# One line of 28 chunks in the last stage, the loads ahead of the constants, and head norms on column groups

## The diff under test

- The constants are made inside the first stage's block. SyncE raises the seven semaphores of the x loads, issues these loads, and only then raises its others and loads the weights. Each engine raises the semaphores that it signals itself, in all three stages.
- A chunk's four sums of squares (two of q, two of k) go to four groups of 32 columns of one bank, with a constant that has 32 columns, and one maximum is taken for the chunk.
- The third stage is one unrolled line of 28 chunks, in which the second layer of a chunk runs nine steps behind its projection. A norm is taken one step ahead of its chunk, the group norm has two sets of tiles, its averages go to spare columns of the bank of the scores, and the transposes of a chunk run in its second-layer step. The attention's low parts move from VectorE to GpSimd.

```diff
+                for s in x_loaded:
                     sp.sem_inc(s, START)
...
                 for c in range(NC):
                     load_x(0, c)
-                    if c == 0:
-                        sp.dma_start(w[:], w_qkv.rearrange("(h p) n -> p h n", p=P)).then_inc(w_loaded, 16)
+                for s in sems["SP"]:
+                    if s not in x_loaded:
+                        sp.sem_inc(s, START)
+                sp.dma_start(w[:], w_qkv.rearrange("(h p) n -> p h n", p=P)).then_inc(w_loaded, 16)
...
-                def head_norms(b, i):
-                    pe.wait_ge(squared, START + NQ * b + i + 1)
-                    pe.wait_ge(max_taken, START + NQ * b + i)
-                    nc.tensor.matmul(bank_n[:, 0:CW], k["head_sum_bf"][:], square[:, i % SR, :],
-                                     start=True, stop=True).then_inc(summed, 1)
+                def head_norms(b, c):
+                    pe.wait_ge(squared, START + NQ * b + 4 * (c + 1))
+                    pe.wait_ge(max_taken, START + NC * b + c)
+                    for j in range(4):
+                        last = nc.tensor.matmul(bank_n[j * HD:(j + 1) * HD, 0:CW], k["head_of_32_bf"][:],
+                                                square[:, (4 * c + j) % SR, :], start=True, stop=True)
+                    last.then_inc(summed, 1)
...
+    N = NC * B
+    BEHIND = NC + 2
+    AR, YR, HR = 3, 14, 3
...
+                for s in range(N + BEHIND + 1):          # TensorE
+                    back = s - BEHIND
+                    b = after_last(s, 2)
+                    if b is not None:
+                        pe.wait_ge(sig_done, START + max(0, back))
+                        gn[b % 2].average_spread(pe, b // 2)
+                    if s == BEHIND:
+                        pe.wait_ge(w_split, START + 4)
+                    if 0 <= back < N:
+                        f_g_h(back)
+                        if b is not None:
+                            pe.wait_ge(gn[b % 2].var_done, START + 2 * (b // 2) + 2)
+                        scores(back)
+                    if 0 < back <= N:
+                        weighted_h(back - 1)
+                    b = after_last(s, 1)
+                    if b is not None:
+                        pe.wait_ge(sig_done, START + max(0, back + 1))
+                        gn[b % 2].average_means(pe, b // 2)
+                    if s < N:
+                        project(s)
+                    if 0 <= back < N:
+                        transposes(back)
...
+                def split_att(n):                         # GpSimd
+                    pool.wait_ge(att_split_high, START + n + 1)
+                    nc.gpsimd.tensor_tensor(att_low[:, n % AR], att[:, n % AR], att_high[:, n % AR].bitcast(F32),
+                                            ALU.subtract).then_inc(att_split, 1)
...
+                for s in range(N + BEHIND + 1):          # VectorE
+                    back = s - BEHIND
+                    b = after_last(s, 2)
+                    if b is not None:
+                        gn[b % 2].variance(dve, b // 2)
+                    b = after_last(s, 1)
+                    if b is not None:
+                        gn[b % 2].aggregate(dve, b // 2)
+                    if 0 <= back < N:
+                        h_rows(back)
+                    if 0 <= back + 1 < N:
+                        norm(back + 1)
+                    if 0 < back <= N:
+                        results(back - 1)
+                    if b is not None:
+                        gn[b % 2].spread(dve, b // 2)
+                    if 0 <= back + 1 < N:
+                        split_yn(back + 1)
+                    if s < N:
+                        add_residual(s)
```

More of the change, by code:

```diff
@@ L89, in build_consts @@
     )
[L90 to L121, removed]
@@ L122, in build_consts, with make_consts, step, blocks @@
-    return k
+    k["made"] = ctx.enter_context(nc.semaphore("consts_made"))
+    return k
+def make_consts(nc, k, pool):
+    made = k["made"]
+    count = 0
+    def step(ins):
+        nonlocal count
+        ins.then_inc(made, 1)
+        count += 1
+        pool.wait_ge(made, count)
+    def blocks(t, value, rows, width):
+        n = t.shape[1] // width
+        v = t[:].rearrange("p (n w) -> p n w", w=width)
+        step(nc.gpsimd.memset(t[:], value))
+        step(nc.gpsimd.affine_select(out=v, in_=v, compare_op=ALU.is_ge, fill=0.0, base=0,
+                                     pattern=[[-rows, n], [0, width]], channel_multiplier=1))
+        step(nc.gpsimd.affine_select(out=v, in_=v, compare_op=ALU.is_ge, fill=0.0, base=rows - 1,
+                                     pattern=[[rows, n], [0, width]], channel_multiplier=-1))
+    step(nc.gpsimd.memset(k["ident"][:], 0.0))
+    step(nc.gpsimd.affine_select(out=k["ident"][:], in_=k["ident"][:], compare_op=ALU.not_equal, fill=1.0,
+                                 base=0, pattern=[[-1, P]], channel_multiplier=1))
+    blocks(k["group_avg"], 1.0 / GSIZE, GSIZE, GSIZE)
+    step(nc.gpsimd.memset(k["minus_half"][:], -0.5))
+    blocks(k["head_of_32"], 1.0, HD, HD // HG)
+    step(nc.gpsimd.tensor_copy(k["head_of_32_bf"][:], k["head_of_32"][:]))
+    blocks(k["row_mask"], 1.0, SIDE, SIDE)
+    step(nc.gpsimd.memset(k["ones"][:], 1.0))
+    step(nc.gpsimd.memset(k["ones_last"][:], 0.0))
+    step(nc.gpsimd.memset(k["ones_last"][0:KLAST], 1.0))
@@ L126 @@
+IDENT_MADE, AVERAGE_MADE, HEADS_MADE = 2, 5, 10
 START = 1
@@ L241, in part_a @@
     PR = 2 * NC
-    SR = 4
+    SR = 5
     XR = 2
@@ L247, in sb, with sem @@
             return ctx.enter_context(nc.sbuf_tensor("a_" + name, shape, dt))
[L249 to L253, removed]
+        sems = dict(SP=[], PE=[], ACT=[], DVE=[], POOL=[])
+        def sem(name, by="SP"):
+            sems[by].append(ctx.enter_context(nc.semaphore("a_" + name)))
+            return sems[by][-1]
         bank = [ctx.enter_context(nc.psum_tensor(f"a_bank{i}", [P, 512], F32)) for i in range(8)]
@@ L338, in _ @@
             def _(pe):
+                for s in sems["PE"]:
+                    pe.sem_inc(s, START)
                 def transposes(b, c):
@@ L410, in _ @@
                 pe.wait_ge(end_dve, START + 2)
-                nc.tensor.matmul(bank_q[0][:, 0:G * B], k["head_sum"][:], kmean2[:], start=True, stop=True) \
-                    .then_inc(end_pe, 1)
+                for g in range(G):
+                    last = nc.tensor.matmul(bank_q[0][g * HD:(g + 1) * HD, 0:B], k["head_of_32"][:],
+                                            kmean2[:, g * B:(g + 1) * B], start=True, stop=True)
+                last.then_inc(end_pe, 1)
             @block.scalar
             def _(act):
+                for s in sems["ACT"]:
+                    act.sem_inc(s, START)
                 def evacuate_x(b, c):
@@ L479, in _ @@
                 evacuate_v(B - 1, False)
+                act.wait_ge(image_max, START + B)
+                nc.scalar.copy(k_norms[:], k["norm_max"][G * HD:P, 0:B, 0]).then_inc(end_act, 1)
             @block.gpsimd
             def _(pool):
+                for s in sems["POOL"]:
+                    pool.sem_inc(s, START)
                 def split_x(b):
@@ L505, in _ @@
             def _(dve):
+                for s in sems["DVE"]:
+                    dve.sem_inc(s, START)
                 v = nc.vector
@@ L537, in low_parts @@
                             norm(b, i // 4 + 2)
-                        if i >= 3:
-                            take_max(b, i - 3)
+                        if i % 4 == 2 and i > 4:
+                            take_max(b, i // 4 - 1)
                         dve.wait_ge(q_high, START + NQ * b + i + 1)
@@ L543, in low_parts @@
                                                op1=ALU.subtract).then_inc(q_low, 1)
[L544 to L548, removed]
+                    take_max(b, NC - 1)
+                    dve.wait_ge(max_taken, START + NC * (b + 1))
+                    v.reduce_max(k["norm_max"][:, at(b), :], chunk_max[:], AX.X).then_inc(image_max, 1)
                 def values(b, more):
@@ L628, in sb, with sem @@
             return ctx.enter_context(nc.sbuf_tensor("b_" + name, shape, dt))
[L630 to L634, removed]
+        sems = dict(SP=[], PE=[], ACT=[], DVE=[], POOL=[])
+        def sem(name, by="SP"):
+            sems[by].append(ctx.enter_context(nc.semaphore("b_" + name)))
+            return sems[by][-1]
         scores = ctx.enter_context(nc.psum_tensor("b_scores", [P, SINGLE + 1, 512], F32))
@@ L822, in _ @@
             def _(sp):
-                for s in sems:
+                for s in sems["SP"]:
                     sp.sem_inc(s, START)
@@ L1097, in before @@
-        def before(c, slots):
-            return max(0, c - slots + 1)
-        def slot_users(c):
-            return max(0, c - 1)
+        att_loaded = [sem(f"att_loaded{i}") for i in range(AR)]
+        x_loaded = [sem(f"x_loaded{i}") for i in range(YR)]
+        z_stored = [sem(f"z_stored{i}") for i in range(2)]
```

(206 more changed lines are left out.)

345 lines of the change are left out of this document (121 added, 224 removed).

## The computation

```python
# layer 0: attention over all 3136 tokens of an image, 8 heads of 32
qkv = einsum('bhwc,cd->bhwd', gn(x), w_qkv)
attn = softmax(einsum('bnqd,bnkd->bnqk', q * scale, k * scale))
x = x + einsum('bhwc,cd->bhwd', einsum('bnqk,bnkd->bnqd', attn, v), w_proj)
# layer 1: attention with a sigmoid inside each row of 56 tokens
f, g, h = gn(x) @ Wf + bf, gn(x) @ Wg + bg, gn(x) @ Wh + bh
x = x + einsum('bhij,bhjo->bhio', sigmoid(einsum('bhik,bhjk->bhij', f, g)), h)
# gn: 32 groups of 8 channels, mean and variance over a whole image
```

## Where the time went without the edit

| | |
|---|---|
| time, median of 3 | 3250.56 us (3250.35 to 3253.38) |
| the profiled execution: time, span | 3251.02 us, 3248.3 us |
| busy share of the span | TensorE 95%, VectorE 89%, ScalarE 84%, GpSimd 9% |
| mean granted TensorE clock | 0.987 |
| weighted values of the attention, four heads on different column groups | 11,200 matmuls, 551 ns mean of one, 1343.3 us busy |
| maximum of a head norm on VectorE | 112, 623 ns each |
| a chunk on VectorE in the last stage: half a result, low part of the norm, low part of the attention | 0.70 us, 1.10 us, 1.09 us |
| first projection of the last stage, its first second-layer matmul | 2909.57 us, 2945.70 us |

### One profiled run, no edit

The page is one execution under the profiler, slowest core; times in us unless marked ns, Lnnn a source line. Parts: engine busy times, 40 slices in busy tenths (PEclk is TensorE's granted clock), DMA queues, the critical chain, the costliest instruction groups (busy, mean ns, idle before and its releaser), DMA issues. The chain is left out here.

```text
span 3248.3 us, 78672 instructions
## 1 busy us (share of the span) xinstructions
PE 3099.2 (95%) x32842; PEld 1470.3 (45%) x32842; DVE 2894.9 (89%) x2167; ACT 2744.3 (84%) x3450; POOL 306.1 (9%) x475
## 2 busy tenths in 40 slices
PE   6998999999999999999999999999999999968998
PEld 5887333333333333333333333333333333337777
DVE  6886899999999999999999999999999999977665
ACT  4554899999999999999999999999999999954443
POOL 2112000000000000000000000000000000000011
PEclk9999999999999999999999999999999999989999
DMA  7886300020012002100200020002000000023332
GB/s 256 302 301 263 138 25 25 19 82 22 25 32 69 23 24 62 47 16 22 84 26 16 25 82 25 25 16 82 25 25 18 23 22 25 19 89 109 119 119 63
DMA packets 130968, 226.22 MB, mean 70 GB/s; under 512 B 16852, under 2 KB 113552, under 8 KB 129616
## 3 DMA queue, kind: packets, MB, share of 16 engines
q1 hardware_dynamic: 118320, 207.68, 18.9%
q0 software_dynamic: 12320, 13.83, 1.9%
HBM read 117.64 MB, written 103.81 MB: 68 GB/s over the span
## 5 line engine op out<-in xcount | busy, mean ns | idle before, releaser
L904 ACT ACTIVATE b_prob<-b_scores 128x448 f32<-128x448 f32 (+1 forms) x2800 | 2386.6, 918 | 86.5 <-PE b_scores L747 86.5
L794 DVE TENSOR_TENSOR b_part<-b_part,b_prob 128x1792 f32<-128x1792 f32 x1120 | 2183.0, 2014 | 117.5 <-ACT b_prob L904 111.8
L757 PE MATMUL b_out<-b_prob,b_v_st 128*32 128x448 f32 x11200 | 1343.3, 551 | 35.6 <-ACT b_att L800 35.4
L747 PE MATMUL b_scores<-b_q_st,b_k_st 32*128 32x448 f32 x16800 | 1235.4, 395 | 11.6 <-DMA b_k_st<-k_scratch 10.1
L747 PEld LDWEIGHTS b_scores<-b_q_st,b_k_st 32*128 32x128 f32 x16800 | 693.4, 183 | 1053.7 <-ACT b_prob L904 921.0
L757 PEld LDWEIGHTS b_out<-b_prob,b_v_st 128*32 128x32 f32 x11200 | 230.6, 108 | 472.1 <-issue 411.6
L790 DVE TENSOR_TENSOR b_part<-b_prob 128x1792 f32<-128x1792 f32 x112 | 224.6, 2021 | 16.6 <-ACT b_prob L904 16.6
L1009 POOL DMA_DIRECT2D sums_scratch<-b_sums x55 | 32.4, 590 | 1179.8 <-ACT b_sums L805 1179.8
L1014 POOL DMA_DIRECT2D inv_scratch<-b_inv_few x55 | 30.2, 549 | 963.1 <-DVE b_inv_few L956 942.2
L1019 POOL DMA_DIRECT2D b_inv<-inv_scratch x220 | 109.2, 502 | 92.0 <-DMA inv_scratch<-b_inv_few 84.8
L1285 ACT COPY c_y_nat<-c_bank 112x512 f32<-112x512 f32 x56 | 30.4, 589 | 92.7 <-PE c_bank L1189 92.7
(11 more groups left out here) (130 smaller groups left out, 2148.9 us busy)
## 6 DMA issues: line engine op xcount, KB each, us to landing
q_scratch<-a_parts SPq DMA_DIRECT2D x56, 448.0 KB, 7.8
k_scratch<-a_parts SPq DMA_DIRECT2D x56, 448.0 KB, 7.7
b_q_st<-q_scratch SPq DMA_DIRECT2D x56, 448.0 KB, 3.9
a_x_in<-in_x SPq DMA_DIRECT2D x28, 448.0 KB, 8.8
xT_scratch<-a_xT SPq DMA_DIRECT2D x4, 3136.0 KB, 10.4
att_scratch<-b_att SPq DMA_DIRECT2D x56, 224.0 KB, 2.0
c_att<-att_scratch SPq DMA_DIRECT2D x28, 448.0 KB, 5.2
c_yT<-xT_scratch SPq DMA_DIRECT2D x28, 448.0 KB, 5.7
```

What stands on the lines that cost most here:

```text
L747: last = nc.tensor.matmul(scores[:, bank_of(side, h), 0:CW], k_st[g][ks][rows, cols], q_st[rows, slot, qs, :], start=n == 0, stop=n == len ...
L757: last = nc.tensor.matmul(out_ps[h * HD:(h + 1) * HD, 0:CW], v_st[g][:, kt, h * HD:(h + 1) * HD], prob[:, ring, h, :], start=kt == 0, stop ...
L794: nc.vector.tensor_tensor(out, out, prob[:, ring(kt)], ALU.add).then_inc(added, 1)
L904: nc.scalar.activation(prob[0:m, n % RING, to, :], scores[0:m, of, 0:CW], ACT.Exp, bias=-SHIFT) \
```

## A guess before measuring

TensorE was taken to bound both stages the change touches. Start 11, first-stage body 13, last stage 24 and fewer increments 1 sum to 49 us faster: 3201 us, range 3184 to 3220.

## On the chip

Faster: a run takes 1.4% less time than it did.

| | before | after |
|---|---|---|
| time, median (4 runs each) | 3251.97 us | 3207.22 us (3206.44 to 3210.54) |
| ratio | | 0.9864, 95% interval 0.9847 to 0.9882 |
| span of the profiled execution | 3248.3 us | 3205.2 us |
| mean granted TensorE clock | 0.987 | 0.989 |

A forecast was written before the change was run, and what follows sets the result against it.

The forecast's parts named there:

- The last stage: Last stage: one line of chunks recovers most of 33 us and some 3 at the first image, less 11 at the drain; net 24.
- three changes of image: Last stage: a change takes 31.4 us where two chunks take 20.4, so 11 lost, three times; most of 33 us recovered.
- a drain in which chunks no longer overlap a projection: End of the last stage: nine chunks wait on VectorE and hold transposes, about 1.2 us each, 11 us given back.
- The start: First stage: first load no longer waits for constants and some fifty increments, x no longer queues behind weights; 11 us gained.
- Ahead of the last stage's first load: Stages two and three: fewer semaphore increments before their loads, 1 to 2 us gained, counted as 1 in the sum.
- The body of the first stage: First stage: 21 of 28 head-norm matmuls per image go if four column groups share time; 17 us, counted as 13.
- The first image of the last stage: Last stage: the line of chunks gains some 3 us at the first image.
- What holds the body of the first stage back: First stage: transfers, already at a share of 1.05, may hold some matmul savings back, so 13 us counted instead of 17.
- The maxima off the path: First stage: the 84 maxima an image that leave VectorE were off the path; no gain counted for them.

## Afterwards

### Why the prediction was right, and which of its terms were off

The forecast was 3201 us, 49 us faster, with a range of 3184 to 3220; the measured time is 3207.2, 44.7 us faster. The main cause is that TensorE no longer stops or does needless work on a path that it sets. The three parts and the number that shows each:

- **The last stage, 18.8 us.** With the line of chunks alone in the old kernel, the time fell from 3252.2 to 3233.4 us. The forecast read three changes of image, each 11 us longer than the two chunks in it, and a drain in which chunks no longer overlap a projection. Both came. The first two changes now cost 0.4 us each. The third, into the image whose chunks have no projection beside them, had cost 13.6 us (27.4 from chunk 6 to chunk 1, where two such chunks take 13.8) and costs 0.7. A chunk of the drain takes 8.9 us: the 6.9 of the second layer, 0.9 of transposes and 1.1 of waiting. Over nine chunks the waiting alone is about 10 us, near the 11 that were forecast for waiting and transposes; the transposes lay elsewhere before. The stage by stretches, from the traces: first load to first second-layer matmul 42.6 us before and 44.1 after; from there to the scores of the second chunk 15.2 in both; to the last scores 277.9 and 256.6; to the end 9.5 and 10.8.
- **The start, 10 to 12 us.** The forecast said 11. The first projection moved from 39.5 to 27.8 us, and with the old start put back into the changed kernel the time rose by 10.1 us. About 2.7 us of this part are semaphore increments: 54 of them, 0.058 us apart, stood ahead of the old kernel's first load, and seven stand there now. Ahead of the last stage's first load there are 21 instead of 45, which fits the 1.4 us by which the stretch from the attention's first load to that one got shorter; the forecast had 1 to 2.
- **The body of the first stage, 11.5 us.** The forecast said that 21 of 28 head-norm matmuls an image go if four column groups share their time. They do: four took 0.30 us and a further group of four 0.19, about one matmul's time (0.20). From the first q to the first v matmul the four images took 157.3 us together instead of 167.9. With each group issued three times the kernel took 10.1 us more and these stretches 7.1 more, of the 10.6 that the further groups take, so TensorE sets these chunks for the most part. With 16 more maxima an image inside the loop over the chunks it took 3206.1 us, no more than without them, so the relief of VectorE is not what pays. The Trainium skill, in "TensorE: Matmul & The Clock Gate", section "Part 3: Packing small matmuls — row/col tiling", says that matmuls whose outputs lie at different groups of 32 partitions run at the same time; the trace agrees, with 0.19 us for a further group of four.

The steps that missed:

- **The first image of the last stage: forecast 3 us gained, measured 1.6 lost.** This is the term that was mis-sized, and most of the distance from 24 to 18.5 us in this stage. From the first load to the first second-layer matmul it takes 44.1 us instead of 42.6, and in five other traces with the same line of chunks 43.7 to 45.9. The nine projections do overlap the group norm's chain, and the last statistics of image 0 come 4.9 us earlier after the first load, but the chain from their end to the first second-layer matmul grew from 8.1 to 14.5 us. The timeline of the changed kernel along it, and the window of the projection between the two averages (length, PE, PEld, DVE, ACT, POOL, clock, DMA share, GB/s):

```profile
2908.05 2.04 DVE L1390 TENSOR_TENSOR c_w_low<-c_w_all,c_w_high 128x640 fp32r<-128x640 f32 x1
...
2910.02 0.53 DVE L193 BATCH_NORM_AGGREGATE c_moments<-c_chunk_stats 128x2 f32<-128x42 f32 x2
...
2910.70 0.35 PE L198 MATMUL c_bank<-c_moments,group_avg 128*128 128x2 f32 x2 [4.29 <-DVE c_moments L193]
...
2911.28 0.77 DVE L207 TENSOR_TENSOR c_off<-c_moments,c_mean 128x2 f32<-128x2 f32 x1
...
2912.29 0.16 DVE L212 TENSOR_TENSOR c_var<-c_spread,c_moments 128x2 f32<-128x2 f32 x1
...
2914.99 0.28 PE L217 MATMUL c_bank<-c_var,group_avg 128*128 128x2 f32 x2
...
2916.79 0.14 DVE L222 TENSOR_SCALAR c_spread<-c_bank 128x2 f32<-128x2 f32 x1
...
2917.73 2.07 POOL L1361 TENSOR_TENSOR c_att_low<-c_att,c_att_high 128x896 fp32r<-128x896 f32 x1
2917.79 2.69 DVE L1411 TENSOR_SCALAR c_yn<-c_y,c_mean,c_rstd 128x448 f32<-128x448 f32 x2 [0.85 <-POOL c_rstd L227]
...
2922.67 0.61 PE L240 MATMUL c_bank<-c_yn_high,c_w_high 128*64 128x448 f32 x1 [4.87 <-issue]
```

```profile
2910.91:2914.31 3.40, 3.40 (x12) 3.01 (x12) 1.88 (x5) 0.94 (x1) 1.13 (x1) 0.52 0.99 331
```

  The low part of the second layer's weights stands ahead of the aggregate in VectorE's order and takes 2.0 us of the chain, and the offset behind it takes 0.77; both ran beside GpSimd's low parts, and with those back on VectorE the same two took 0.80 and 0.16. The second average waits 2.5 us on TensorE behind a whole projection (variance at 2912.45, average at 2914.99). TensorE had been idle for 4.3 us ahead of the first average, and most of that projection ran at the lower of the clock's two levels: the granted clock was 0.52, and nine steps from matmul to matmul took 3.4 us, where 0.20 us each is usual. The result of the average then waits 1.5 us on VectorE, which has a chunk's residual and statistics first. And the first pair of norms takes 2.7 us instead of the 0.9 that a pair takes alone, since it starts with GpSimd's low part. GpSimd also makes the first projection of the stage later: 8.2 us after the first load, 6.4 before. No run took these waits away one by one. With the attention's low parts put back on VectorE the first projection came 6.4 us after the first load again, but the first second-layer matmul 46.0 us after it instead of 44.1, and the time was 3206.0 us.
- **The end: not forecast, 1.3 us lost.** From the last scores to the end the changed kernel takes 10.8 us, the old one 9.5, since the transposes of the last chunk and their evacuation now lie there.
- **What holds the body of the first stage back.** The forecast took 17 us by counting matmuls and came down to 13 for the transfers. The body gained 11.5, but the traces show no wait of an engine for a store there. A chunk went from 5.83 or 5.93 to 5.55 us: the group of four costs 0.30 rather than 0.20 us in the place where it stands, and in three of the four images TensorE waits 0.2 to 0.3 us a chunk for ScalarE's last square ahead of it (the group starts 0.13 us after the square's end each time). That the number was near is luck; the reason given for it was not what the trace shows. The same first stage took 270.4 us in another trace, where it began 1.9 us later, so 2 or 3 us between single traces decide nothing.
- **The maxima off the path: right for those inside the loop over the chunks, not for those behind it.** The forecast took 84 maxima an image off VectorE; that is the number for all four images, 21 each. Five further maxima an image behind the loop's last item cost 14.9 us in all, 0.75 each, as the evacuation of the values waits behind them on VectorE. The change itself went from three there to one; the stretches behind the loop are only 0.8 us shorter over the four images, so this is a small part of its gain.

### What to carry to other kernels

Where a norm over a whole image stands between two products, run the second far enough behind the first that the norm of one image lies under full chunks of the others: that turned stops of 11 us into 0.4 us each, at the price of a drain that overlaps no projection. Sums with few output rows belong together in one bank on different column groups, which gives back TensorE's time and lets one reduction serve four. Ask of every operation that leaves a busy engine whether that engine sets the end there, and whether it stands in the loop or in the single chain behind it.

### What the runs showed of the hardware that was not expected

An operation that was moved away to relieve VectorE made it busier. The changed kernel has 56 norms of 128x448 on VectorE in its last stage. Beside GpSimd's subtraction (128x896, 2.09 us) 17 of them took 1225 to 1259 ns and one 2264; beside the product with the mask that GpSimd runs right behind it (1.24 us) 17 took 1318 to 1323; the other 21 took 501 to 509. With the subtraction on VectorE, where GpSimd's product comes after the norms, all took 502 to 511 ns. Over five chunks VectorE was busy for 41.0 us instead of 39.2. The Trainium skill, in "SBUF — State Buffer", section "SBUF: two separate sides", says that VectorE and GpSimd share one pair of ports, and that among the instructions that need it the one that starts first holds it to its end while the other waits in full. The trace agrees: the pair of norms that began 0.06 us after GpSimd's subtraction of 2.07 us took 2.69 us, where a pair alone takes 0.93. Here it cost nothing in the full chunks, as TensorE set them.
